# Modulation, shift and value bias as row products on TensorE, statistics spread by TensorE, and the feed-forward walked by weight halves

## What was changed

The step `DC` goes, and ca is made by `M` and `MT` like the other modulations. `M` puts the two halves of a row on different column groups, in four pieces of four matmuls, into one bank instead of two, and `MT` turns both halves at once (4 matmuls instead of 8). sa @ Wqkv becomes `SAM` (24 matmuls of 256 columns on four column groups), a copy by ScalarE, and `SAT` (6 small matmuls); the value bias becomes `TWM` (4 matmuls), a copy and `TWT` (4). The statistics of the first 512 rows are spread over the partitions by 8 matmuls (`BCP`) instead of a transpose, a store and a broadcast load. The first K product (`K0`) goes by pairs of contraction tiles for both output halves. The wmod tiles of ca are loaded ahead of some other operands. The feed-forward does all four row blocks of a batch with one weight half before the other half; the last block is gated, added and stored in two halves, by SyncE's queue. All order lists are new.

```diff
-    ("RT0", (0, 0), "A", None), ("DC", (0,), "B", None), ("DC", (1,), "B", None), ("DC", (2,), "B", None),
...
+    ("BCP", (), "A", None), ("M", (0, 0), "B", None), ("M", (0, 1), "B", None), ("M", (0, 2), "B", None),
+    ("M", (0, 3), "B", None), ("MT", (0,), "B", None), ("K0", (0,), "C", None), ("K0", (1,), "C", None),
+    ("K0", (2,), "C", None), ("K0", (3,), "C", None), ("V", (0, 0, 0), "D", None), ("M", (1, 0), "B", ("M", 0)),
...
         def f_no(b, j, h, p):
-            return 8 * b + 4 * j + 2 * h + p
+            return 8 * b + 4 * h + 2 * j + p
...
+            sp.wait_ge(y_half_made, 1)
+            dst, src = last_rows(0)
+            sp.dma_start(dst, src).then_inc(st_y_last, 16)
...
-                    for ct in range(CT):
-                        last = nc.tensor.matmul(ps[:, ct * B:(ct + 1) * B], wm[wm_slot(k)][:, ct * P:(ct + 1) * P],
-                                                scT[:, k * B:(k + 1) * B], start=(k == 0 and ct == 0), stop=(k == CT - 1),
-                                                skip_group_check=True)
-                    last.then_inc(mod_used, 1)
...
-                    for k in range(4 * hf, 4 * hf + 4):
+                    for k in range(2 * r, 2 * r + 2):
                         n = CT * s + k
-                        q = 32 * (k % 4)
                         pe.wait_ge(ld_wm[wm_slot(n)], 16 * wm_turn(n))
                         for half in range(2):
-                            cols = slice(half * BANK, (half + 1) * BANK)
-                            last = nc.tensor.matmul(ps[q:q + 32, cols], scT[:, k * B:k * B + 32], wm[wm_slot(n)][:, cols],
-                                                    start=(k < 4), stop=(k >= 4))
+                            q = 64 * (k % 2) + 32 * half
+                            last = nc.tensor.matmul(ps[q:q + 32, 0:BANK], scT[:, k * B:k * B + 32],
+                                                    wm[wm_slot(n)][:, half * BANK:(half + 1) * BANK],
+                                                    start=(r == 0), stop=(r == 3))
...
-                    for k in range(CT):
-                        last = nc.tensor.matmul(ps[:, k * B:(k + 1) * B], mod_rows[:, k * P:(k + 1) * P], sel,
-                                                start=True, stop=True)
+                    for c in range(4):
+                        last = nc.tensor.matmul(ps[:, BANK + 2 * B * c:BANK + 2 * B * (c + 1)], mod_rows[:, c * P:(c + 1) * P],
+                                                sel_half, start=True, stop=True)
...
+                            last = nc.tensor.matmul(ps[:, at:at + P], stat[:, 0, k, t:t + 1].to_broadcast([P, P]), ident,
+                                                    start=True, stop=True)
...
-                    for f in range(3 * DT):
-                        for k in range(CT):
-                            last = nc.tensor.matmul(ps[:, f * B:(f + 1) * B], w_raw[f // DT][:, k, f % DT * P:(f % DT + 1) * P],
-                                                    modT[:, SA, :, k], start=(k == 0), stop=(k == CT - 1))
+                    for part in range(3):
+                        for k in range(CT):
+                            q = 32 * (k % 4)
+                            last = nc.tensor.matmul(ps[q:q + 32, part * D:(part + 1) * D], saT[:, k * B:k * B + 32],
+                                                    w_raw[part][:, k, :], start=(k < 4 and part != 1), stop=(k >= 4),
+                                                    skip_group_check=True)
...
-                    for ct in range(CT):
-                        for d in range(DT):
-                            last = nc.tensor.matmul(ps[:, ct * B:(ct + 1) * B], wo_raw[0][:, d, ct * P:(ct + 1) * P],
-                                                    bias_qkv[:, 2 * DT + d, :], start=(d == 0), stop=(d == DT - 1))
+                    for d in range(DT):
+                        for half in range(2):
+                            q = 64 * d + 32 * half
+                            last = nc.tensor.matmul(ps[q:q + 32, 0:BANK], bias_pad[:, d * B:d * B + 32],
+                                                    wo_raw[0][:, d, half * BANK:(half + 1) * BANK], start=True, stop=True)
...
+                elif what == "K0":
+
+                    c = i[0]
+                    pe.wait_ge(w_lo_made, 1 + c // 2)
+                    for ct in range(2 * c, 2 * c + 2):
+                        pe.wait_ge(h0_lo_made, ct + 1)
+                        for m in range(DT):
+                            last = product3(ps[:, m * BANK:(m + 1) * BANK], both(w_hi, w_lo, ct, slice(D + m * P, D + (m + 1) * P)),
+                                            both(h_hi[0], h_lo[0], ct, slice(None)), ct == 0, ct == CT - 1)
```

More of the change, by code:

```diff
@@ L25 @@
 MOD_COLUMN = (1, 0, 2, 3, 4, 5)
-PARTS = ((1, 0), (1, 1), (2, 0), (2, 1), (0, 0), (0, 1))
+PARTS = ((1, 0), (1, 1), (0, 0), (0, 1), (2, 0), (2, 1))
+PLACE = {0: 0, 3: 1, 4: 2, 2: 3, 5: 3}
 STATS = 5
@@ L39, in host_constants @@
     sel = np.zeros((P, B), np.float32)
+    sel_half = np.zeros((P, 2 * B), np.float32)
     for q in range(4):
@@ L42, in host_constants @@
             sel[32 * q + b, b] = 1
+            sel_half[32 * q + b, B * (q % 2) + b] = 1
     pick = np.zeros((2, P, P), np.float32)
@@ L53, in host_constants @@
                             pick[side, row, 32 * block + r] = 1
-    return np.concatenate([np.eye(P, dtype=np.float32), sel, which], 1), pick
+    return np.concatenate([np.eye(P, dtype=np.float32), sel, sel_half, which], 1), pick
 PE_ORDER = [
[137 rows of a table removed]
[141 rows of a table added]
 ]
 ACT_ORDER = [
-    ("WQH", (1, 0), None), ("WQH", (1, 1), None), ("SC", (0, 0), "A"), ("SW", (0, 0), None), ("LBC", (0, 0), None),
-    ("WQH", (2, 0), None), ("HH", (0, 0, 0), None), ("HH", (0, 0, 1), None), ("HH", (0, 0, 2), None),
-    ("HH", (0, 0, 3), None), ("WQH", (2, 1), None), ("WQH", (0, 0), None), ("WQH", (0, 1), None),
[56 rows of a table removed]
[58 rows of a table added]
@@ L414 @@
-    ("LRES", 3, 1, 0, 0), ("LRES", 3, 1, 0, 1), ("LRES", 3, 1, 1, 0), ("LRES", 3, 1, 1, 1),
+    ("LN", 0, 0), ("LN", 0, 1), ("Lsm",), ("LN", 0, 2), ("LN", 0, 3), ("Lid",), ("LWq", 1, 0), ("LT", 0, 0, 0),
+    ("LT", 0, 0, 1), ("Lwm", 0, 0), ("Lwm", 0, 1), ("Lwm", 0, 2), ("Lwm", 0, 3), ("Lwm", 0, 4), ("Lwm", 0, 5),
+    ("Lwm", 0, 6), ("Lwm", 0, 7), ("LT", 0, 0, 2), ("LWq", 1, 1), ("LT", 0, 0, 3), ("LWq", 0, 0), ("LWq", 0, 1),
+    ("LN", 0, 4), ("LN", 0, 5), ("LN", 0, 6), ("LN", 0, 7), ("LWq", 2, 0), ("LWq", 2, 1), ("LT", 0, 1, 0),
@@ new lines @@
+    ("LT", 0, 1, 1), ("LT", 0, 1, 2), ("LT", 0, 1, 3), ("Lwm", 1, 0), ("Lwm", 1, 1), ("Lwm", 1, 2), ("Lwm", 1, 3),
+    ("Lwm", 1, 4), ("Lwm", 1, 5), ("LW", 0), ("LN", 1, 0), ("Lwm", 1, 6), ("Lwm", 1, 7), ("LN", 1, 1),
+    ("Lwm", 2, 0), ("Lwm", 2, 1), ("Lwm", 2, 2), ("Lwm", 2, 3), ("LN", 1, 2), ("Lwm", 2, 4), ("Lwm", 2, 5),
+    ("Lwm", 2, 6), ("Lwm", 2, 7), ("LN", 1, 3), ("LT", 1, 0, 0), ("LT", 1, 0, 1), ("LT", 1, 0, 2), ("Lwm", 3, 0),
+    ("LT", 1, 0, 3), ("Lwm", 3, 1), ("Lwm", 3, 2), ("Lwm", 3, 3), ("LN", 1, 4), ("SW", 1, 0), ("LN", 1, 5),
@@ new lines @@
+    ("LBC", 1, 0), ("RS_", 0), ("LN", 1, 6), ("LN", 1, 7), ("Lwm", 3, 4), ("Lwm", 3, 5), ("Lwm", 3, 6),
+    ("Lwm", 3, 7), ("LN", 2, 0), ("RS_", 1), ("Lwm", 4, 0), ("Lwm", 4, 1), ("SW", 1, 1), ("Lwm", 4, 2),
+    ("Lwm", 4, 3), ("LN", 2, 1), ("LBC", 1, 1), ("Lwm", 4, 4), ("Lwm", 4, 5), ("Lwm", 4, 6), ("Lwm", 4, 7),
+    ("LN", 2, 2), ("Lwm", 5, 0), ("Lwm", 5, 1), ("Lwm", 5, 2), ("Lwm", 5, 3), ("LN", 2, 3), ("Lwm", 5, 4),
[14 rows of a table added]
+    ("LRES", 0, 0, 0, 0), ("LRES", 0, 0, 0, 1), ("LW2", 1, 0), ("LRES", 0, 1, 0, 0), ("LW2", 1, 1),
@@ new lines @@
+    ("LRES", 0, 1, 0, 1), ("LRES", 0, 0, 1, 0), ("LRES", 0, 0, 1, 1), ("LW2", 1, 2), ("LW2", 1, 3), ("LW2", 1, 4),
+    ("LW2", 1, 5), ("LRES", 0, 1, 1, 0), ("LX", 5), ("LRES", 0, 1, 1, 1), ("LRES", 1, 0, 0, 0),
[6 rows of a table added]
+    ("LW2", 3, 4), ("LRES", 2, 1, 1, 0), ("LX", 13), ("LRES", 2, 1, 1, 1), ("LRES", 3, 0, 0, 0),
+    ("LRES", 3, 0, 0, 1), ("LW2", 3, 5), ("LR2", 3), ("LX", 14), ("LW2", 3, 6), ("LG2", 3), ("LX", 15),
+    ("LRES", 3, 1, 0, 0), ("LRES", 3, 1, 0, 1), ("LRES", 3, 0, 1, 0), ("LRES", 3, 0, 1, 1), ("LW2", 3, 7),
@@ L415 @@
+    ("LRES", 3, 1, 1, 0), ("LRES", 3, 1, 1, 1),
 ]
 POOL_ORDER = [
[24 rows of a table removed]
[24 rows of a table added]
 ]
@@ L457, in build_block @@
         pair = {n: ctx.enter_context(nc.psum_tensor(f"pair{n}", [P, 2 * BANK], F32)) for n in "ABCD"}
-        consts = sb("consts", [P, P + B + 1])
-        ident, sel, which = consts[:, 0:P], consts[:, P:P + B], consts[:, P + B:P + B + 1]
+        consts = sb("consts", [P, P + 3 * B + 1])
+        ident, sel, sel_half = consts[:, 0:P], consts[:, P:P + B], consts[:, P + B:P + 3 * B]
+        which = consts[:, P + 3 * B:P + 3 * B + 1]
         small = sb("small", [P, CT * B + 3 * DT + 2 * CT])
@@ L465, in build_block @@
```

(242 more changed lines are left out.)

16 lines of the change are left out of this document (removed), and 700 rows, old and new, of tables (ACT_ORDER, DVE_ORDER, PE_ORDER, POOL_ORDER).

## The program it belongs to

```python
mod = (_silu(c) @ wmod).reshape(4, 6, 1, -1)          # c 4x1024, wmod 1024x6144
sa, ca, ga, sb, cb, gb = (mod[:, n] for n in range(6))
ga = (2 * (ga >= 0) - 1) * jnp.maximum(jnp.abs(ga), 0.25)   # gb likewise
h = _layernorm(x) * (1 + ca) + sa                     # x 4x1024x1024
qkv = h @ Wqkv + bqkv                                 # Wqkv 1024x768
q, k, v = split(qkv)                                  # 4x1024x256 each
attn = softmax(q @ k.T / 16)
x = x + ga * ((attn @ v) @ Wo + bo)                   # Wo 256x1024
h = _layernorm(x) * (1 + cb) + sb
x = x + gb * (h @ (weight.T + lora_of_batch) + bias)  # weight 1024x1024
```

## Baseline

| what | before |
|---|---|
| time, median of 3 (lowest to highest) | 1089.79 us (1084.35 to 1091.16) |
| the profiled execution's own time | 1085.82 us |
| span in the profile | 1084.0 us |
| TensorE matmul (PE) busy | 1046.5 us, 97% |
| TensorE weight load (PEld) busy | 876.0 us, 81% |
| VectorE (DVE) busy | 660.6 us, 61% |
| ScalarE (ACT) busy | 308.6 us, 28% |
| chain that ended last | PE 94%, DMA 2%, issue 2%, DVE 1%, SPq 1% |
| DMA in the first and second 27.1 us slice | 336 and 384 GB/s |

### Profiler output for the unedited kernel

The page is one execution under the profiler, slowest core; times in us unless marked ns, Lnnn a source line. Parts: engine busy times, 40 slices in busy tenths (PEclk is TensorE's granted clock), DMA queues, the critical chain, the costliest instruction groups (busy, mean ns, idle before and its releaser), DMA issues.

```text
span 1084.0 us, 13209 instructions
## 1 busy us (share of the span) xinstructions
PE 1046.5 (97%) x5323; PEld 876.0 (81%) x5323; DVE 660.6 (61%) x823; ACT 308.6 (28%) x458; POOL 232.5 (21%) x183
## 2 busy tenths in 40 slices
PE   2999999999999999999999999999999999999995
PEld 2888787788888888988888887888788888888884
DVE  3564376559874367744466856775876775776521
ACT  1211134222224212332232534222333233322300
POOL 0000000032320033202013113543222323422310
PEclk9997899999999999999999999999999999999998
DMA  8934565566640246203244516745554564364321
GB/s 336 384 136 175 192 237 214 193 235 231 206 147 1 98 165 223 98 1 138 96 141 170 151 62 234 247 156 171 193 199 152 185 227 155 122 208 156 135 78 39
DMA packets 54492, 181.28 MB, mean 167 GB/s; under 512 B 5792, under 2 KB 6368, under 8 KB 54432
## 3 DMA queue, kind: packets, MB, share of 16 engines
q1 hardware_dynamic: 44864, 145.83, 39.0%
q0 software_dynamic: 9248, 33.56, 8.1%
q10 hardware_dynamic: 320, 1.06, 0.2%
HBM read 146.77 MB, written 33.65 MB: 166 GB/s over the span
## 4 chain that ended last, share of the span: by engine, by line
PE 94%; DMA 2%; issue 2%; DVE 1%; SPq 1%; ACT 0%; POOL 0%; POOLq 0%; ACTq 0%
PE pairC L1290 8%; PE pairC L1291 8%; PE pairC L1292 8%; PE pairB L1292 6%; PE pairB L1290 6%; PE pairB L1291 6%; PE pairD L1290 6%; PE pairD L1291 6%; PE pairD L1292 6%; PE pairA L1290 6%; PE pairA L1291 6%; PE pairA L1292 6%; PE pairB L1306 3%; PE pairB L1343 2%; DMA wm<-in_wmod 1%
## 5 line engine op out<-in xcount | busy, mean ns | idle before, releaser
L886 POOL TENSOR_TENSOR xr<-xr,row_bc 128x1024 f32<-128x1024 f32 x32 | 80.5, 2522 | 145.3 <-DMA xr<-in_x 108.5
L899 POOL TENSOR_TENSOR res<-res,row_bc 128x1024 f32<-128x1024 f32 x32 | 80.8, 2527 | 98.0 <-DMA res<-x_dram 97.7
L1290 PE MATMUL pairB<-w_hi,h_hi 128*128 128x512 f32 (+1 forms) x224 | 81.2, 363 | 0.0
L1292 PE MATMUL pairB<-w_hi,h_lo 128*128 128x512 f32 (+1 forms) x224 | 81.1, 362 | 0.0
L1291 PE MATMUL pairB<-w_lo,h_hi 128*128 128x512 f32 (+1 forms) x224 | 80.8, 361 | 0.0
L1290 PE MATMUL pairC<-w_hi,h_hi 128*128 128x512 f32 (+1 forms) x224 | 77.6, 346 | 0.0
L1292 PE MATMUL pairC<-w_hi,h_lo 128*128 128x512 f32 (+1 forms) x224 | 77.4, 346 | 0.0
L1291 PE MATMUL pairC<-w_lo,h_hi 128*128 128x512 f32 (+1 forms) x224 | 77.4, 345 | 0.0
L891 POOL DMA_DIRECT2D x_dram<-xr x32 | 18.2, 570 | 229.4 <-DVE xr L1214 229.1
L1292 PE MATMUL pairD<-w_hi,h_lo 128*128 128x512 f32 (+1 forms) x176 | 65.5, 372 | 0.0
L1291 PE MATMUL pairD<-w_lo,h_hi 128*128 128x512 f32 (+1 forms) x176 | 65.5, 372 | 0.0
(11 more groups left out here) (324 smaller groups left out, 2642.2 us busy)
## 6 DMA issues: line engine op xcount, KB each, us to landing
wm<-in_wmod SPq DMA_DIRECT2D x48, 512.0 KB, 6.1
xr<-in_x SPq DMA_DIRECT2D x34, 512.0 KB, 4.3
z_cols<-in_x_cols SPq DMA_DIRECT2D x32, 512.0 KB, 6.2
x_dram<-xr POOLq DMA_DIRECT2D x32, 512.0 KB, 3.2
xs<-x_dram SPq DMA_DIRECT2D x32, 512.0 KB, 4.6
w2t<-in_w2t SPq DMA_DIRECT2D x32, 512.0 KB, 4.5
res<-x_dram SPq DMA_DIRECT2D x32, 512.0 KB, 4.8
out_y<-res POOLq DMA_DIRECT2D x32, 512.0 KB, 3.2
```

What stands on the lines that cost most here:

```text
L886: nc.gpsimd.tensor_tensor(xt, xt, row_bc[:, :], ALU.add).then_inc(residual_made, 1)
L899: nc.gpsimd.tensor_tensor(rt, rt, row, ALU.add).then_inc(residual2_made, 1)
L1290: nc.tensor.matmul(out, left[0], right[0], start=first, stop=False)
L1292: return nc.tensor.matmul(out, left[1], right[0], start=False, stop=last)
```

## Measured

Run time went down by 4.4%.

| what | before | after |
|---|---|---|
| time, median (lowest to highest) | 1089.59 us (1084.35 to 1091.16) | 1041.30 us (1040.17 to 1042.57) |
| ratio after to before | | 0.9563, 95% interval 0.9533 to 0.9592 |
| the profiled execution's own time | 1085.82 us | 1042.57 us |
| span in the profile | 1084.0 us | 1040.8 us |

The kernel is 48.3 us faster by the medians. The profiled execution of before is one of its quicker ones, so the two traces explain 43.2 us of that, the difference of their spans.

What follows compares the result with a forecast made beforehand. The prediction took TensorE to bound the kernel. Gains of 20 (start), 14.5 (shift product), 6 (value bias, turnings), 3 (clock) and 2 us (tail), less 2, sum to some 44, giving 1045 us, range 1034 to 1058.

Steps and rivals of the forecast that it cites:

- The start: Ahead of the first K product: ca as rows, paced by loads, K at about 29 us, about 20 us gained.
- The way K is fed: First K product: VectorE feeds it in gaps, both halves done by 43 us, work that fits in 11 us.
- The shift product: Behind K's start: 18.5 us before, estimated 4 as rows with its turning, so 14.5 us gained.
- the clock behind it: TensorE's clock behind the shift product, 0.61 before: without the tiny matmuls 3 us come back.
- Value bias and turnings: TensorE work removed: value bias from 4.0 to about 1.8 us, five turnings from 1.68 to about 0.9 each, together 6.
- The tail: End of the kernel: two operations of 1.22 us are halved and the store leaves earlier, 2 us gained.
- What was set against the gain: Loss counted against the gains: smaller modulation pieces and some waits on VectorE, about 2 us.
- the forecast's 21.5 us for this stretch: Between K's start and last gating: shift product 14.5, value bias and turnings 6, clock 3, less about 2 us.
- The feed-forward by halves: Feed-forward walked by weight halves: removes no matmul, TensorE hardly waits there, so nothing was counted.
- the feared waits: Feed-forward: TensorE waits one block of about 11 us per batch; with the early gain starved, ending near 1092 us.

## Looking back

### Why the prediction was right, and where its sizes were off

The forecast was 1045 us in a range of 1034 to 1058, faster; the changed kernel took 1041.3 us against 1089.6 us.

**The main cause** is that two blocks of tiny matmuls, four moving columns each behind a full weight load, left TensorE's list, which has almost no gap once the first K product has begun (before the change 3.1 us idle in the 1021.6 us from there to the last matmul). The block for ca took 27.4 us ahead of K and the one for the shift product 18.5 us behind it. With the ca block put back alone the kernel took 1055.0 us, 13.7 more; with the shift block put back alone 1058.5 us, 17.2 more. With both put back, together with the old path of the first statistics and the old order of loads, it took 1076.7 us, so these four parts carry 35.4 of the 48.3 us. What the rest of the change carries was read from the traces, and none of it was put back alone.

**The start.** The forecast had the tiny matmuls for ca set the start before the change and the loads after it, with the last load it counted in by about 23 us, K's start near 29 us, the first chunk's K done by 43 us, and 20 us gained. TensorE waited for the last wmod tile until 24.8 us; K started at 30.6 us and was done at 44.3 us. By K's start the gain is 50.4 - 30.6 = 19.8 us, by equal work (the first 24 matmuls of K) 57.6 - 38.6 = 19.0 us. So the size was right and the loads do set the pace, but the forecast's path was not complete. The statistics spread by TensorE were not in its sum: with their way through DRAM put back alone, K starts 4.3 us later, since normalising then starts at 25.5 us rather than 17.6. With the ca block put back alone it starts 13.0 us later, and with the wmod tiles loaded later alone 2.9. And the load that ends last for K is not a wmod tile but the third piece of x behind them: VectorE normalises it from 26.1 to 28.5 us and only then takes up ca, which TensorE had turned by 27.7 us.

**The way K is fed.** The forecast had VectorE feeding K in gaps. There were none: TensorE was busy without a break from 31 to 48 us. K was slow at first because of the clock: at 0.52 between 31 and 36 us one of its matmuls takes 0.43 us, afterwards 0.24 us. That K took 13.7 us and was done near the forecast time, with this step wrong, is luck.

**The shift product.** The forecast had 4 us for the row form and 14.5 gained. It is 2.59 + 1.45 = 4.04 us. The 3 us for the clock behind it was a little too much. With the block put back alone the kernel takes 17.2 us more, of which the block itself is 14.6; of the other 2.6 up to 1.0 us is a later start of K in that trace. The windows say the same: 13 us at 0.71 before lose 3.8 us and 4 us at 0.62 after lose 1.5, so 2.3 us came back, an estimate.

**Value bias and turnings.** The forecast was 6 us. The value bias went from 4.0 us to 1.04 + 1.03 = 2.07, and a turning from 1.68 us to 0.79: 1.9 us and, for five turnings, 4.5 us.

**The tail.** The forecast was 2 us; from the start of VectorE's last gating to the end of the span it is 11.8 - 9.3 = 2.5 us.

**What was set against the gain.** The forecast took 2 us off for smaller modulation pieces and waits on VectorE. Neither shows: from the first K product to the last matmul TensorE is idle for 3.1 us before and 1.6 us after, and a piece of eight matmul records takes 0.9 to 1.0 us where sixteen took 1.87. The work, clock and waits read off above still add up to some 24 us between K's start and the last gating, and the traces differ there by 20.9; 0.8 us of this is K's slower first half, the rest was not found. So that the forecast's 21.5 us for this stretch fits is in part luck.

**The feed-forward by halves.** The forecast counted nothing, and the feared waits did not come: between 700 and 1000 us TensorE was idle for 1.2 us before and for 0.2 us after. The order was not tried alone; that it carries next to nothing is argued from this idle time and not shown. With the two blocks, the statistics' path and the loads put back together, the rest of the change still gained 11 to 16 us, and the turnings, the value bias and the tail account for 8.9 of it, so 2 to 7 us are left that no run gives to the order or to anything else.

**What stays open.** The sum of the forecast, 44 us, is close to the 43.2 us between the traces. The medians differ by 48.3 us, because the trace of before comes from an execution 3.8 us under its median, and that of after from one 1.3 us over. The kernel before spreads over 7 us, the changed one over 2.4. In seven further runs of the kernel before, spans go from 1083.6 us at a mean granted clock of 0.985 to 1090.2 us at 0.983. The 0.002 are 2.2 us of some 1087, a third of the 6.6 us between these two, so the clock as it is recorded does not explain the spread, and its cause stays open.

### What to carry to other kernels

A matmul with four moving columns took as long here as its weight load (TensorE's matmuls and its weight loads were both busy throughout, 100 ns a record at full clock), and a long run of them also lost the clock, for itself and for what came next. Turn such a product round, so that the small operand is stationary in a 32-column group and the large one moves, and turn the small result back. When TensorE is full, time taken off its list comes off the kernel almost one to one, as the 14.5 us taken off for the shift product did; with it put back the kernel lost 17.2 us. What stands ahead of the first large product has several paths, here tiny matmuls, a trip through DRAM and the order of loads, and when one is shortened the next takes over: only with all of them shortened does the start move the whole way.

### What the runs showed of the hardware that was not expected

TensorE's clock can fall while the engine is never idle. In the kernel with the shift block put back, 20 tiny matmul records ran in the first 2 us at 0.97 (100 ns each), and then 11 in 2 us at 0.50 (182 ns each), back to back. At 100 ns each all 96 records would have taken 9.6 us, an estimate, so about half of the block's 18.65 us is the price of the lower of the two levels, 1.2 instead of 2.4 GHz.

The page "TensorE: Matmul & The Clock Gate" of the Trainium skill, section "LDWEIGHTS (loading the stationary operand)", puts a weight load at its columns divided by 1.2, in ns. By that, 128 columns take 107 ns, an estimate. The trace agrees within a tenth at full clock (from one weight load and matmul record to the next 100 ns here, 107 ns in the first 3 us with the ca block put back) and has 182 ns at half.

The profile's clock column can read 1.00 where the pace is the slow one. The kernel before runs its ca block with this window (window, its us, PE busy us with the records in brackets, PEclk, DMA share, GB/s):

```profile
21.00:24.00 3.00, 3.00 (x16) 1.00 1.02 408
```

That is 16 records in 3 us, the same pace as at 0.50 in the kernel with the ca block put back, where matmuls had run just before and the clock had first been at 1.00. The first K matmuls behind it take 0.43 us each at a column of 1.00 as well, where 0.24 us is the pace at full clock. In an early stretch the length of a known matmul tells the clock better than the column.
